# A list column for each GpSimd call in written-out turns, and lanes for three tiles by one transfer

### What is the reference?

```python
# layer 1:  mean over a node's edges of the source rows
aggregated = jax.ops.segment_sum(x[src], dst, num_segments=num_nodes)
# layer 2:  a matrix by edge type
msg_input = jnp.concatenate([x[src], x[dst]], axis=-1)
all_msgs = jnp.einsum('ec,tch->eth', msg_input, Wmsg) + bmsg
messages = jnp.take_along_axis(all_msgs, edge_type[:, None, None], axis=1)[:, 0]
agg = jax.ops.segment_sum(messages, dst, num_segments=N)
# layer 3:  source rows times a norm of the edge
msg = x[row] * norm[:, None]
out = jax.ops.segment_sum(msg, col, num_segments=N) + b
```

### What was edited?

GpSimd's loops over the turns are written out in Python, so that each call names its own column of `to_blk` (or of `fetch_list`) in place of a copied one; the copies on ScalarE, their tiles and the semaphore between go. ScalarE waits, before it fills a slot, for the scatter of that slot alone, and no longer for the fetched scatter. In layer 2 GpSimd waits itself for the fetched scatter of the turn before, and calls the four fetches after the fourth and fifth tile, where it called them after the third and fourth. SyncE brings the lanes of three tiles (three and two in layer 2) by one transfer once the last of them has been used.

```diff
 def fills_before(stage, r):
-    return sum(RR for s in FILLS[:FILLS.index(stage)] if s != ("s", 2) or r < WIDE)
+    return sum(RR for s in FILLS[:FILLS.index(stage)] if s[0] == "g" or r % LANE_SETS == 0)
...
             def load_lanes(layer, i):
                 wide = SPAN[layer]
-                for r in range(wide):
+                for r in range(0, RING, LANE_SETS):
+                    n = min(LANE_SETS, wide - r)
                     if layer > 1 or not first_of(i):
-                        sp.wait_ge(src_hots, i * wide + (GATHERED[layer] - wide + r + 1))
+                        sp.wait_ge(src_hots, i * wide + (GATHERED[layer] - wide + r + n))
                     sp.sem_inc(issued, 1)
-                    sp.dma_start(lane_bc[r // LANE_SETS][:, r % LANE_SETS, :],
-                                 lane_rows[int(layer == 2), bass.ds(i * (RING * BLK) + r * BLK, BLK), :].rearrange(
-                                     "c n -> (c n)")[None, :].broadcast_to([P, BLK * P])).then_inc(rows_in[r], 16)
+                    sp.dma_start(lane_bc[r // LANE_SETS][:, 0:n, :].rearrange("p r n -> p (r n)"),
+                                 lane_rows[int(layer == 2), bass.ds(i * (RING * BLK) + r * BLK, n * BLK), :].rearrange(
+                                     "c n -> (c n)")[None, :].broadcast_to([P, n * BLK * P])).then_inc(rows_in[r], 16)
...
                 def scatter_block(i, r):
                     pool.wait_ge(staged, i * SPAN[layer] + (GATHERED[layer] + RING + r + 1))
                     pool.sem_inc(issued, 1)
+                    t = i * RING + r
                     pool.indirect_dma_start(
-                        gbuf, bass.IndirectOffsetOnAxis(idx_blk[:, r:r + 1], 0), node_rows[:, r, :], None,
+                        gbuf, bass.IndirectOffsetOnAxis(to_blk[:, t:t + 1], 0), node_rows[:, r, :], None,
                         bounds_check=NBLK - 1, oob_is_err=False).then_inc(sent[r], 16)
 
                 def fetch_messages(i, k):
-                    if k == 0:
-                        pool.wait_ge(fetch_listed, i + 1)
-                        pool.sem_inc(issued, 1)
                     pool.indirect_dma_start(
                         fetched_rows[:, k, 0:D], None, msg_rows,
-                        bass.IndirectOffsetOnAxis(fetch_idx[:, k:k + 1], 0)).then_inc(fetched, 16)
+                        bass.IndirectOffsetOnAxis(fetch_list[:, i, k:k + 1], 0)).then_inc(fetched, 16)
...
-                    def mixed_turn(i):
+                    for i in range(RR):
                         for r in range(WIDE):
                             scatter_block(i, r)
-                            if r == 0 and not first_of(i):
+                            if r == 0 and i > 0:
                                 scatter_fetched(i - 1)
-                            if r in (2, 3):
+                            if r == WIDE - 2 and i > 0:
+                                pool.wait_ge(fetched_sent, 16 * i)
+                                pool.sem_inc(issued, 1)
+                            if r >= WIDE - 2:
                                 for k in range(2):
-                                    fetch_messages(i, 2 * (r - 2) + k)
-
-                    mixed_turn(0)
-                    with pool.Fori(1, RR) as i:
-                        mixed_turn(i)
+                                    fetch_messages(i, 2 * (r - WIDE + 2) + k)
                     scatter_fetched(RR - 1)
                 else:
-                    with pool.Fori(0, RR) as i:
+                    for i in range(RR):
                         for r in range(RING):
                             scatter_block(i, r)
...
                         act.wait_ge(gathered, i * wide + (RING + base + r + 1))
-                        if r % IDX == 0:
-                            n = min(IDX, wide - r)
-                            for k in range(r, r + n):
-                                if layer > 1 or not first_of(i):
-                                    act.wait_ge(sent[k], i * 16 + 16 * sends_before(layer, k))
-                            act.copy(idx_blk[:, r:r + n], to_blk[:, bass.ds(at, n)])
+                        if layer > 1 or not first_of(i):
+                            act.wait_ge(sent[r], i * 16 + 16 * sends_before(layer, r))
+                            act.sem_inc(issued, 1)
...
-                        if layer == 2 and r == 2:
-                            if not first_of(i):
-                                act.wait_ge(fetched_sent, i * 16)
-                            act.copy(fetch_idx[:, :], fetch_list[:, bass.ds(i, 1), :].rearrange(
-                                "p a k -> p (a k)")).then_inc(fetch_listed, 1)
...
-                        dve.wait_ge(rows_in[r], i * 16 + (16 * fills_before(("s", layer), r) + 16))
+                        if r % LANE_SETS == 0:
+                            dve.wait_ge(rows_in[r], i * 16 + (16 * fills_before(("s", layer), r) + 16))
+                            dve.sem_inc(issued, 1)
```

More of the change, by code:

```diff
@@ L87 @@
 LANE_SETS = RING // 2
-IDX = 3
 PAY = 8
@@ L267, in gnn_kernel @@
         fetch_g = B[:, 5 * COLS:5 * COLS + RR * BLK].rearrange("p (i k) -> p i k", k=BLK)
-        fetch_idx = sb("fetch_idx", [P, BLK + 1], U32)
         first_b = sb("first_b", [GROUPS, 2, GROUPS])
@@ L289, in gnn_kernel @@
         to_blk = sb("to_blk", [P, TILES], U32)
-        idx_blk = sb("idx_blk", [P, RING], U32)
         lanes = sb("lanes", [P, TILES * BLK], BF16)
@@ L354, in gnn_kernel @@
         own_part, own_added = sem("own_part"), sem("own_added")
-        msgs_out, fetch_listed, fetched, fetched_sent = (sem(s) for s in (
-            "msgs_out", "fetch_listed", "fetched", "fetched_sent"))
+        msgs_out, fetched, fetched_sent = (sem(s) for s in ("msgs_out", "fetched", "fetched_sent"))
         turned_lanes, lane_rows_made, lane_rows_out = (sem(s) for s in (
@@ L687, in scatter_block @@
                     pool.sem_inc(issued, 1)
+                    t = i * RING + r
                     pool.indirect_dma_start(
-                        gbuf, bass.IndirectOffsetOnAxis(idx_blk[:, r:r + 1], 0), node_rows[:, r, :], None,
+                        gbuf, bass.IndirectOffsetOnAxis(to_blk[:, t:t + 1], 0), node_rows[:, r, :], None,
                         bounds_check=NBLK - 1, oob_is_err=False).then_inc(sent[r], 16)
                 def fetch_messages(i, k):
-                    if k == 0:
-                        pool.wait_ge(fetch_listed, i + 1)
-                        pool.sem_inc(issued, 1)
                     pool.indirect_dma_start(
                         fetched_rows[:, k, 0:D], None, msg_rows,
-                        bass.IndirectOffsetOnAxis(fetch_idx[:, k:k + 1], 0)).then_inc(fetched, 16)
+                        bass.IndirectOffsetOnAxis(fetch_list[:, i, k:k + 1], 0)).then_inc(fetched, 16)
                 def scatter_fetched(i):
-                    pool.wait_ge(fetched, i * (16 * BLK) + 16 * BLK)
+                    pool.wait_ge(fetched, 16 * BLK * (i + 1))
                     pool.sem_inc(issued, 1)
                     pool.indirect_dma_start(
-                        gbuf, bass.IndirectOffsetOnAxis(fetch_idx[:, BLK:BLK + 1], 0),
+                        gbuf, bass.IndirectOffsetOnAxis(fetch_list[:, i, BLK:BLK + 1], 0),
                         fetched_rows[:, :, :].rearrange("p k w -> p (k w)"), None,
@@ L1678, in typed_hots @@
                     for r in range(wide):
-                        dve.wait_ge(rows_in[r], i * 16 + (16 * fills_before(("s", 2), r) + 16))
+                        if r % LANE_SETS == 0:
+                            dve.wait_ge(rows_in[r], i * 16 + (16 * fills_before(("s", 2), r) + 16))
+                            dve.sem_inc(issued, 1)
                         dve.wait_ge(gathered, i * wide + (base + RING - 2 + r + 1))
```

### Where does the old version spend its time?

The page is one execution under the profiler, slowest core; times in us unless marked ns, Lnnn a source line. Parts: engine busy times, 40 slices in busy tenths (PEclk is TensorE's granted clock), DMA queues, the critical chain, the costliest instruction groups (busy, mean ns, idle before and its releaser), DMA issues.

```text
span 4153.3 us, 90899 instructions
## 1 busy us (share of the span) xinstructions
PE 2987.2 (72%) x22101; PEld 2603.2 (63%) x22102; DVE 2490.4 (60%) x6634; ACT 1096.6 (26%) x3584; POOL 1920.9 (46%) x1876
## 2 busy tenths in 40 slices
PE   8455444444288867766887899999799957776996
PEld 7232322222187737666887599998778856666885
DVE  7666666666477783333777544444367773333887
ACT  0111000000011154443222231222232047778003
POOL 3777777777700126664000177776744016664000
PEclk9999999999999988999999999999999979998998
DMA  6444444444377617775774354444367717665884
GB/s 191 139 147 142 145 146 140 147 140 147 112 238 239 204 29 241 239 241 183 235 234 147 135 158 151 155 153 149 108 206 226 250 40 234 230 234 185 263 266 123
DMA packets 499449, 736.60 MB, mean 177 GB/s; under 512 B 79317, under 2 KB 308702, under 8 KB 498382
## 3 DMA queue, kind: packets, MB, share of 16 engines
q1 hardware_dynamic: 404958, 498.38, 40.1%
q0 software_dynamic: 94448, 237.72, 15.7%
HBM read 486.89 MB, written 294.76 MB: 188 GB/s over the span
## 4 chain that ended last, share of the span: by engine, by line
POOL 23%; PE 21%; issue 18%; DMA 18%; DVE 8%; ACT 5%; DVEq 3%; SPq 2%; POOLq 1%; ACTq 1%
POOL slots L642 18%; DMA gbuf<-ring_raw,idx_blk 11%; PE ps L1218 11%; POOL gbuf L688 3%; PE ps L1244 3%; DMA ring_raw<-gbuf 2%; ACT ring_raw L846 2%; DMA ring_raw<-slots 2%; DVEq L428 2%; DVE hot_raw L1644 2%; PE ps L1097 2%; DVE hot_raw L1636 1%; DMA ring_raw<-msg_rows,fetch_idx 1%; POOL ring_raw L696 1%; PE ps L1292 1%
## 5 line engine op out<-in xcount | busy, mean ns | idle before, releaser
L1218 PE MATMUL ps<-ring_raw,hot_raw 128*128 128x128 f32 (+2 forms) x8256 | 1028.8, 282 | 185.2 <-DVE hot_raw L1636 129.6
L688 POOL DMA_INDIRECT gbuf<-ring_raw,idx_blk x731 | 747.9, 1023 | 893.0 <-DMA msg_rows<-big 426.1
L1218 PEld LDWEIGHTS ps<-ring_raw,hot_raw 128*128 128x128 f32 x8256 | 971.0, 193 | 254.3 <-DVE hot_raw L1636 104.3
L642 POOL DMA_INDIRECT slots<-ring_raw,idx_edges x782 | 763.4, 976 | 241.0 <-issue 241.0
L1244 PE MATMUL ps<-big,hot_raw 128*128 x5160 | 593.0, 277 | 39.7 <-ACT ring_raw L849 36.5
L1244 PEld LDWEIGHTS ps<-big,hot_raw 128*128 128x128 f32 x5160 | 584.3, 193 | 48.8 <-issue 47.9
L1132 PE MATMUL ps<-big 128*49 128x343 bf16 (+6 forms) x784 | 263.4, 489 | 405.5 <-DVE big L1532 404.1
L1132 PEld LDWEIGHTS ps<-big 128*49 128x49 bf16 x784 | 113.9, 159 | 548.1 <-DVE big L1532 314.0
L1654 DVE TENSOR_TENSOR big<-big,ps 128x128 f32 (+2 forms) x1032 | 294.6, 285 | 268.6 <-PE ps L1218 228.1
L1636 DVE SCALAR_TENSOR_TENSOR hot_raw<-ring_raw,back,lane_ids 128x512 f32<-128x512 f32 x516 | 385.4, 747 | 88.4 <-DMA ring_raw<-gbuf 41.6
L1255 PE MATMUL ps<-big,hot_raw 128*128 x2064 | 288.4, 301 | 126.6 <-ACT ring_raw L846 96.2
(11 more groups left out here) (262 smaller groups left out, 3514.3 us busy)
## 6 DMA issues: line engine op xcount, KB each, us to landing
ring_raw<-gbuf SPq DMA_DIRECT2D x774, 268.0 KB
ring_raw<-slots SPq DMA_DIRECT2D x258, 272.0 KB
ring_raw<-in_edge_attr SPq DMA_DIRECT2D x111, 448.0 KB, 3.8
zr<-lane_rows SPq DMA_DIRECT2D x387, 128.0 KB
zt<-lane_rows SPq DMA_DIRECT2D x344, 128.0 KB
pays_raw<-key_rows SPq DMA_DIRECT2D x112, 224.0 KB
big<-src_rows SPq DMA_DIRECT2D x112, 112.0 KB
slots<-ring_raw,idx_edges POOLq DMA_INDIRECT x782
```

The costliest lines, as they stand in the source:

```text
L642: pool.indirect_dma_start(edges, bass.IndirectOffsetOnAxis(idx_edges[0:n, u, j:j + 1], 0), edge_rows[0:n, u, j, :], None).then_inc(scatter ...
L688: pool.indirect_dma_start(gbuf, bass.IndirectOffsetOnAxis(idx_blk[:, r:r + 1], 0), node_rows[:, r, :], None, bounds_check=NBLK - 1, oob_is ...
L1218: ins = pe.matmul(bank(r % 3, width), hots[:, r, j * P:(j + 1) * P], rows[:, j, 0:width], start=j == 0, stop=j == BLK - 1)
```

### How long did it take before?

| what | us |
|---|---|
| median of 3 runs | 4153.32 (4146.16 to 4156.34) |
| profiled execution: its own time, span | 4155.49, 4153.3 |
| mean granted TensorE clock | 0.958 of full |
| busy: PE, DVE, POOL, ACT | 2987.2, 2490.4, 1920.9, 1096.6 |
| source stage of layer 1, about 1545 to 1925 | 380 long, PE busy 270.3, POOL 248.5, ACT 166.8, DMA 0.70 |
| source stage of layer 2, about 2360 to 3020 | 660 long, PE busy 595.7, POOL 463.6 |
| source stage of layer 3, about 3405 to 3795 | 390 long, PE busy 280.0, POOL 241.0, ACT 274.7, DMA 0.68 |
| scatter of the edges (L642), 782 calls in a row | POOL busy 763.4, idle 241.0 between calls, all of it put down to issue |
| share of GpSimd's scatters to `gbuf` in the chain that ended last | 11.2% as DMA, 3.4% as POOL |

### What happened to the run time?

Faster: a run takes 2.6% less time than it did.

The changed kernel takes 4042.51 us (4039.02 to 4048.88, 8 runs) where the kernel before, beside it, took 4152.82. The ratio is 0.9737, 95% interval 0.9727 to 0.9748: 110 us or 2.6% less.

The account below looks back on a forecast made before the run. The prediction took a ring through ScalarE's three-scatter wait to bound layers 1 and 3, and TensorE (13.8 us) and GpSimd (13.6) to nearly fill layer 2's turn. Savings of 47 + 50 + 26 = 123 us gave 4030 us, range 3985 to 4085.

Parts of the forecast that it names:

- 47, 50 and 26 us: Predicted savings in the source stages of layers 1, 3 and 2, in that order, 123 us together.
- the reason given for layers 1 and 3: Layers 1 and 3: ScalarE's wait for three scatters closes the turn; a wait per slot leaves GpSimd bounding, 7.9 us.
- the reason given for layer 2: Layer 2: the copies' waits go, the later fetches lose 1.3 us of cover; a turn falls from 14.9 to 14.3 us.
- the ring of one landing, three calls of GpSimd and ScalarE's copies: Layers 1 and 3 before: 4.8 us landing, 3.8 of calls and 0.5 of copies make a 9.1 us turn.
- GpSimd's six calls would then bound: Layers 1 and 3 after: six calls at 1.28 us take 7.7 us, above the new ring's 7.0.
- 0.2 for denser traffic: Layer 1 after: denser DMA traffic adds 0.2 us to GpSimd's 7.7, giving a turn of 7.9 us.
- The way to a slower end: All source stages: fetching written-out instructions makes GpSimd calls 1.6 us, not 1.28; adds 99 us, about 4250; slower: chance 0.06.
- the copies' waits go: Layer 2: ScalarE's waits tied to the copies disappear, part of the expected fall from 14.9 to 14.3 us a turn.
- the joined lane transfers stay off the path, since VectorE mostly waits for TensorE: Lane transfers joined by the change: expected not to affect the time; no us given.
- 1.3 us of cover: Layer 2: fetches move one tile nearer to the scatter that needs them, losing 1.3 us of time to land.
- the 26 us: Layer 2: predicted saving from a turn falling from 14.9 to 14.3 us.
- the sum: Whole kernel: 47 + 50 + 26 = 123 us less, from layers 1, 3 and 2, giving 4030 us.

### Why was the prediction right, and where it was not?

The prediction was 4030 us, within 3985 to 4085; 4042.51 was measured. It expected 47, 50 and 26 us from layers 1, 3 and 2. The traces show 45.9, 53.4 and 18.9, and 5.1 lost between them. The total was right, and the reason given for layers 1 and 3; the reason given for layer 2 was not.

**The main cause: ScalarE's wait for three scatters.** It was said that the ring of one landing, three calls of GpSimd and ScalarE's copies closes the turn at 9.1 us. Right. With a wait for each slot in its place in the kernel before, and everything else kept (one column copied at a time), the first source stage took 347.3 us for 394.9, and the third 346.8 for 401.6: 102 us, nearly all that the change gains. With the half-turn wait alone put back into the changed kernel they took 394.3 and 399.6 us again.

**What the turn would be.** It was said that GpSimd's six calls would then bound, at 1.28 us a call and 0.2 for denser traffic, 7.9 us. The stretch read after shows 1.32 a call, 7.9 us a turn, and GpSimd without a pause for all but 4 us in 300. With 1.12 us of work added to GpSimd alone in each turn these layers grew by 80 us, 84% of what was added. In 300 us of that run no pause of GpSimd was longer than 0.31 us. So it is GpSimd that bounds, and the next gain there is fewer or cheaper calls. The Trainium skill, page "Perfetto Trace Analysis", section "DMA Instruction — SWDGE (GPSIMD)", says that such a call's row ends when the descriptors are generated and not when the data has moved. The trace agrees: a row of 0.97 us, and a landing 4 to 5 us after it was called. A ring is priced by the landing and an engine's limit by the rows and the gaps between them.

**Written-out loops.** The way to a slower end was that fetching the written-out instructions makes each call 1.6 us. The calls' mean row is 1.01 us before and after, and the gap 0.30. Nothing of it happened. Nor did the written-out loops gain: the kernel that kept them rolled, with a wait for each slot, was as fast in layers 1 and 3.

**Layer 2, the step that failed.** It was said that "the copies' waits go" and would bring the gain, and that "the joined lane transfers stay off the path, since VectorE mostly waits for TensorE". It is the other way round. The changed kernel with a lane transfer for each tile, and all else as changed, the later fetches too, took 652.6 and 659.5 us in this layer in two sessions, where the kernel before took 651.8: without the lanes nothing is gained. The kernel before with joined lanes, and all its waits and copies, took 608.0 us, 44 less, and TensorE idled 4.5 us in 350.

The number of packets is not the reason, or a small part: three separate transfers called at the time of the joined one brought 35 of the 44 us. The last of the single transfers was called 0.6 us behind the fetched scatter, and ScalarE waited for that scatter's landing, 4.3 us from its call in the median, and 2.9 us once no lane transfer was called in between. That VectorE did not wait for its lanes was true, and beside the point: the transfer was felt by another DMA that happened to be in the way. Moving it in time shortens the layer, as the runs show. That it does so by delaying the scatter is read from the timelines, and one kernel shows both cases: with joined lanes the landings took 2.4 to 2.9 us in 21 turns in which the lane transfer was called 3.1 us behind the scatter, and 5.0 to 5.3 in three in which it was called 0.6 us behind. In the changed kernel ScalarE no longer waits for this scatter. There GpSimd stands before it until the fetches have landed, and it could start 3.5 us after the last fetch's call with joined lanes and 4.1 us with single ones.

What the waits are worth in this layer hangs on the rest. With single lanes, a wait for each slot in the kernel before gave 656.8 us, no gain; but that run kept ScalarE's wait for the fetched scatter. Both waits gone, single lanes and the fetches at their old place was not run. With joined lanes and the fetches at their old place the layer takes 608.0 us with the old waits and 608.2 without them, since TensorE is the limit. With the later fetches the wait for three scatters costs 19 us: put back into the changed kernel, it made 651.9 of 632.9.

**The fetches.** It was said that calling them one tile later takes 1.3 us of cover from the scatter that needs them. Right, and its price was not seen. GpSimd stood 0.8 us a turn for it, and with ten calls in a turn of 13.7 us it has no slack to win that back. With the fetches one tile earlier, and nothing else, the changed kernel took 4014.5 us, and layer 2 took 608.2 us for 632.9. The later place gave up 25 us of the 44 that the lanes had brought.

**How near the 26 us came.** A turn of 14.9 us was to become 14.3 in all 43 turns. It was 15.1 and became 14.3, but only in the later part of the layer; some ten turns at its start took 13.5 us in the kernel before already. From the first to the last matmul the layer lost 26.3 us, the number that was named, by luck: a larger gain a turn, over fewer turns, from another cause. The end of the layer had no term in the sum. From the last matmul to the last fetched scatter took 21.7 us before and 29.1 after, and 19.7 with the earlier fetches.

**Joined lanes in layers 1 and 3.** VectorE waits 56 us in 300 for a joined transfer that is called after its third tile. That costs 3 to 4 us a layer by the run with single lanes beside the changed kernel, and not more, since GpSimd has the path.

### What carries over to other kernels?

Where a ring of buffers is released in groups, price the turn as one landing plus the whole group's calls, and not by the engines' busy shares: here that was 9.1 us with no engine busy for three quarters of it. With each slot released by its own landing, the engine that issues the DMAs became the limit, at 7.9 us. Before calling a transfer harmless, ask not only who waits for it but which other DMA is landing at the time: the same three transfers, the last of them called some 4 us later, were worth 35 us here. When two engines are within a few per cent of each other in a turn, an issue order that leaves one call less between a fetch and its use can cost most of its stall in every turn: 0.6 of 0.8 us here.

### What did the runs show of the hardware?

GpSimd's indirect DMA call has two lengths. In 500 us of layer 2 in the changed kernel, 287 calls that overlapped a VectorE instruction took 1.08 us in the mean, and 61 that overlapped none took 0.97. The Trainium skill, page "SBUF — State Buffer", section "SBUF: two separate sides", says that GpSimd can't write descriptors while VectorE runs an operation in a two-port mode. The trace fits, with a cost of 0.1 us a call, and doesn't tell which mode VectorE's one-hots ran in.

The kernel before took 4152 to 4153 us in two sessions and 4172 and 4177 us in the two others. The changed kernel, which was in one of either kind, took 4042.5 and 4048.3. The kernel before differs by 20 us and the changed one by 6; why was not traced.

The memset that was added to GpSimd in layers 1 and 3 also lengthened VectorE's one-hots, though the two share no data: in 300 us of layer 1 those from one of the two lane tiles (`zr`) took 784 ns in the mean, and 521 ns without it.
